# First attention: score blocks for the exponentials taken as one key tile by one query tile of all four heads, with head copies written by transfers inside SBUF

**Trace summary.** The page is one execution under the profiler, slowest core; times in us unless marked ns, Lnnn a source line. Parts: engine busy times, 40 slices in busy tenths (PEclk is TensorE's granted clock), DMA queues, the critical chain, the costliest instruction groups (busy, mean ns, idle before and its releaser), DMA issues. The chain is left out here.

```text
span 2156.3 us, 30866 instructions
## 1 busy us (share of the span) xinstructions
PE 1700.9 (79%) x10529; PEld 1188.4 (55%) x10529; DVE 1316.4 (61%) x2471; ACT 855.8 (40%) x1319; POOL 786.0 (36%) x775
## 2 busy tenths in 40 slices
PE   3958837888898988889849588437659999999475
PEld 3637735444444444444436377325537888888354
DVE  5524445766666666666255244569787666663796
ACT  2313413455555555555523144123223444444232
POOL 2564533533443334333125645313213333334132
PEclk9979975899999999999959799769869999999798
DMA  5121220000000000000041222300010000000000
GB/s 208 34 65 56 77 105 14 1 1 1 1 1 1 1 1 1 1 1 1 1 167 34 65 57 75 107 11 0 0 41 1 1 0 0 0 0 2 0 0 40
DMA packets 36309, 63.14 MB, mean 29 GB/s; under 512 B 7556, under 2 KB 27972, under 8 KB 35140
## 3 DMA queue, kind: packets, MB, share of 16 engines
q1 hardware_dynamic: 27492, 43.70, 6.1%
q0 software_dynamic: 8704, 17.97, 2.5%
HBM read 41.60 MB, written 29.64 MB: 33 GB/s over the span
## 5 line engine op out<-in xcount | busy, mean ns | idle before, releaser
L1732 DVE TENSOR_REDUCE z_parts<-z_pM 128x4 f32<-128x512 f32 x576 | 378.0, 687 | 220.7 <-PE z_pM L1470 157.8
L1649 ACT ACTIVATE z_Pr<-z_pE 128x1024 f32<-128x1024 f32 (+3 forms) x384 | 305.5, 811 | 248.8 <-PE z_pE L1497 246.6
L1470 PE MATMUL z_pM<-z_K,z_Q 128*128 128x512 f32 x576 | 238.8, 454 | 15.2 <-DVE z_parts L1732 7.4
L1838 POOL TENSOR_SCALAR z_K<-z_K,k_headmask 128x512 fp32r<-128x512 f32 x124 | 191.4, 1563 | 126.1 <-DVE z_K L1722 126.1
L1497 PE MATMUL z_pE<-z_Q,z_K 128*128 128x512 f32 (+3 forms) x768 | 231.1, 383 | 0.9 <-ACT z_Pr L1649 0.6
L1329 POOL TENSOR_TENSOR a_pm<-a_Pn,k_mask 128x512 f32<-128x512 f32 x128 | 132.3, 1058 | 271.4 <-PE a_pT L1167 153.2
L1497 PEld LDWEIGHTS z_pE<-z_Q,z_K 128*128 128x128 f32 x768 | 129.9, 189 | 135.3 <-issue 91.3
L1845 POOL TENSOR_SCALAR_AFFINE_SELECT z_Pr<-z_Pr 128x512 f32<-128x512 f32 x128 | 81.2, 634 | 327.8 <-ACT z_Pr L1649 327.8
L415 POOL DMA_INDIRECT slot_results<-m_yq,m_xq x144 | 137.9, 957 | 147.0 <-ACT m_yq L597 125.0
L1510 PE MATMUL z_pO<-z_Pr,z_V 128*9 128x512 f32 (+3 forms) x1536 | 159.7, 488 | 9.5 <-ACT z_oT L1635 9.4
L1470 PEld LDWEIGHTS z_pM<-z_K,z_Q 128*128 128x128 f32 x576 | 108.5, 193 | 81.5 <-DVE z_parts L1732 67.9
(11 more groups left out here) (281 smaller groups left out, 3753.3 us busy)
## 6 DMA issues: line engine op xcount, KB each, us to landing
slot_rows<-in_c_pad SPq DMA_DIRECT2D x2, 4680.0 KB, 22.4
m_xq<-slot_rows SPq DMA_DIRECT2D x36, 260.0 KB, 2.9
m_raw<-in_gu SPq DMA_DIRECT2D x2, 2048.0 KB, 8.5
m_XN<-slot_results SPq DMA_DIRECT2D x8, 512.0 KB, 6.6
m_raw<-slot_results SPq DMA_DIRECT2D x8, 512.0 KB, 7.2
slot_results<-m_yq,m_xq POOLq DMA_INDIRECT x144, 2.2
k_X<-in_x SPq DMA_DIRECT2D x1, 2048.0 KB, 7.4
s_w<-in_w SPq DMA_DIRECT2D x2, 1024.0 KB, 10.0
```

What stands on the lines that cost most here:

```text
L1470: last = mm(pM[n % 2][:, :].rearrange("p (h k) -> p h k", h=4), Q[G % RING][:, qt * P:(qt + 1) * P], K[G % RING][:, :, kb * P:(kb + 1) * P ...
L1649: a.activation(Pr[j % 4][:, h0:h0 + 2, lo:512], pE[e % 2][:, :, lo:512], ACT.Exp, scale=DH0 ** -0.5).then_inc(exp_done, 1)
L1732: v.tensor_reduce(parts[:, qt, kb, :], pM[n % 2][:, :].rearrange("p (h k) -> p h k", h=4), AX.X, ALU.max).then_inc(maxed, 1)
L1838: g_.tensor_scalar(K[G % RING][:, h, c], K4[:, c].bitcast(F32), headmask[:, h:h + 1], None, ALU.mult).then_inc(k_masked, 1)
```

**Starting point.**

| what | value |
|---|---|
| time, median of 3 runs | 2158.64 us (2156.45 to 2166.47) |
| time of the profiled execution | 2158.08 us |
| its span | 2156.3 us |
| TensorE matmuls in flight | 1700.9 us (79%) |
| VectorE busy | 1316.4 us (61%) |
| ScalarE busy | 855.8 us (40%) |
| GpSimd busy | 786.0 us (36%) |
| mean granted TensorE clock | 0.911 of full speed |
| attention's exponential units, first to last | 399.3 to 1065.6 us |

**Task.**

```python
x = x + 0.5 * _L0_ffn_ref(_layernorm(x), ...)      # experts
x = x + _L0_attn_ref(_layernorm(x), Wqkv, Wout, bout)
x = x + 0.5 * _L0_ffn_ref(_layernorm(x), ...)      # experts again
...
def _L0_attn_ref(x, Wqkv, Wout, bout):             # 16 heads of 8 features
    q, k, v = map(merge_heads, jnp.split(x @ Wqkv.T, 3, axis=-1))
    dots = jnp.einsum('bhid,bhjd->bhij', q, k) * dh ** (-0.5)
    dots = jnp.where(causal_mask, -jnp.inf, dots)
    out = jnp.einsum('bhij,bhjd->bhid', jax.nn.softmax(dots, axis=-1), v)
    return out.transpose(0, 2, 1, 3).reshape(b, t, d) @ Wout.T + bout
```

**Patch.** Exponential units become pairs of 128-query tiles of all four heads against one key tile: the keys' tile with all heads is the loaded side, and the moving side is a query copy with one head's rows in each of four blocks (`QM`). The head copies of keys (`KM`) and queries are cleared once and then written by SyncE's transfers from SBUF to SBUF; GpSimd's masking goes away. There are 20 units in a turn in place of 24, and the places of the other work are given anew. The value projections of the stage's head move into the first maxima; some clearing moves from VectorE to GpSimd; `keep_busy` issues matmuls whose results are not read, in the attention's head and ahead of the routed part of both expert stages. Smaller edits are left out below (buffers that share space, waits that follow the new numbers).

```diff
+def keep_busy(nc, C, bank, n):
+    for _ in range(n):
+        nc.tensor.matmul(bank, C["identb"][:, :], C["after_query"][:, :], start=True, stop=True, skip_group_check=True)
...
                 pe.wait_ge(owners_ready, 1)
+                pe.wait_ge(h_ready, ND)
+                keep_busy(nc, C, gu[0][:, 0, :], 80)
...
-        Q = [s.sb(f"Q{u}", [P, SEQ0], F32R) for u in range(RING)]
-        K = [s.sb(f"K{u}", [P, 4, SEQ0], F32R) for u in range(RING)]
-        K4 = s.sb("K4", [P, SEQ0], F32R)
-        high = [s.sb(f"high{u}", [P, 512], F32R) for u in range(2)]
+        Q = [s.sb(f"Q{u}", [P, SEQ0], F32R) for u in range(2)]
+        QK = [s.sb(f"QK{u}", [P, SEQ0], F32R) for u in range(RING)]
+        KM = [s.sb(f"KM{u}", [P, 4, SEQ0], F32R) for u in range(2)]
+        QM = [s.sb(f"QM{u}", [P, 4, SEQ0 // 2], F32R) for u in range(2)]
+        high = s.sb("high", [P, 512], F32R)
...
-        NE, NJ = 24, 12
-        def unit(e):
-            j = e // 2
+        NJ, EU = 12, []
+        for j in range(NJ):
             half, kt = (0, j) if j < 4 else (1, j - 4)
-            return j, half, kt, 2 * (e % 2), max(0, kt - 4 * half) * P
-        cost = [2 * (512 - unit(e)[4]) + 200 for e in range(NE)]
+            for q in range(max(0, kt - 4 * half), 4, 2):
+                EU.append((j, half, kt, q, min(2, 4 - q)))
+        NE, NE0 = len(EU), sum(1 for u in EU if u[1] == 0)
+        FIRST_OF = [min(e for e in range(NE) if EU[e][0] == j) for j in range(NJ)]
+        LAST_OF = [max(e for e in range(NE) if EU[e][0] == j) for j in range(NJ)]
+        cost = [2 * EU[e][4] + 1 for e in range(NE)]
         issued = [-(-NM * sum(cost[:e + 1]) // sum(cost)) for e in range(NE)]
-        AT_M1, AT_O1, AT_K, AT_FIN, AT_O0, AT_Q, AT_M0 = 2, 6, (8, 10), (12, 13), 15, (17, 21), 19
+        AT_V = [LAST_OF[j] + (4 if j == 4 else 3) for j in range(NJ)]
+        AT_TAKE = (AT_V[3] + 1, AT_V[NJ - 1] - NE + 1)
+        AT_M1, AT_O1, AT_K, AT_FIN, AT_O0, AT_Q, AT_M0 = 1, 4, (6, 9), (8, 11), 12, (14, 18), 16
...
             @block.sync
             def _(sp):
                 sp.dma_start(raw, d["qkv_w"]).then_inc(loaded, 16)
-                sp.dma_start(Wt.wo[:, :], d["wout"]).then_inc(wo_loaded, 16)
-                sp.dma_start(Wt.bo[:, :], d["bout"].to_broadcast([P, D])).then_inc(wo_loaded, 16)
+                sp.dma_start(bo, d["bout"].to_broadcast([P, D])).then_inc(bo_loaded, 16)
+                def spread_keys(G, c, done):
+                    for h in range(4):
+                        r = slice(32 * h, 32 * h + 32)
+                        sp.dma_start(KM[G % 2][r, h, c].bitcast(F32), QK[G % RING][r, c].bitcast(F32)).then_inc(done, 16)
+                def spread_queries(G, half):
+                    need(sp, m_kept, 2 * G + half + 1)
+                    need(sp, st_ready, NE * (G - 1) + (NE if half else NE0))
+                    for h in range(4):
+                        r = slice(32 * h, 32 * h + 32)
+                        sp.dma_start(QM[half][r, h, :].bitcast(F32), Q[G % 2][r, half * 512:half * 512 + 512].bitcast(F32)).then_inc(q_masked[half], 16)
+                sp.wait_ge(zeroed, 1)
+                for half in range(2):
+                    sp.wait_ge(split_done, 1 + 2 * half)
+                    spread_keys(0, slice(half * 512, half * 512 + 512), k_first if half else k_masked[0])
+                sp.wait_ge(zeroed, 4)
+                spread_queries(0, 0)
+                sp.wait_ge(split_done, 6)
+                spread_keys(1, slice(0, SEQ0), k_masked[1])
+                for G in range(NG):
+                    spread_queries(G, 1)
+                    if G + 2 < NG:
+                        sp.wait_ge(split_done, 4 * (G + 2) + 2)
+                        sp.wait_ge(sm_ready, NM * (G + 1))
+                        spread_keys(G + 2, slice(0, SEQ0), k_masked[G % 2])
+                    if G + 1 < NG:
+                        spread_queries(G + 1, 0)
+                sp.wait_ge(pv_done, NJ * (NG - 1) + NJ - 3)
+                sp.dma_start(wo, d["wout"]).then_inc(wo_loaded, 16)
...
-                    last = mm(pM[n % 2][:, :].rearrange("p (h k) -> p h k", h=4), Q[G % RING][:, qt * P:(qt + 1) * P],
-                              K[G % RING][:, :, kb * P:(kb + 1) * P], start=True, stop=(kb < qt), skip_group_check=True)
+                    last = mm(pM[n % 2][:, :].rearrange("p (h k) -> p h k", h=4), Q[G % 2][:, qt * P:(qt + 1) * P],
+                              KM[G % 2][:, :, kb * P:(kb + 1) * P], start=True, stop=(kb < qt), skip_group_check=True)
...
                 def exp_unit(G, e):
-                    j, half, kt, h0, lo = unit(e)
-                    if e == 0:
-                        need(pe, m_kept, 2 * G + 1)
-                    if e == 8:
-                        need(pe, m_kept, 2 * G + 2)
+                    j, half, kt, q, n = EU[e]
+                    if e in (0, NE0):
+                        need(pe, q_masked[half], 64 * (G + 1))
                     if G == 0 and e < 2:
                         need(pe, xl_ready, NW)
                         need(pe, v_kept, NW)
                     need(pe, exp_done, NE * G + e - 1)
-                    for h in (h0, h0 + 1):
-                        last = mm(pE[e % 2][:, h - h0, lo:512], K[G % RING][:, h, kt * P:(kt + 1) * P],
-                                  Q[G % RING][:, half * 512 + lo:half * 512 + 512], start=True, stop=True)
+                    for i in range(n):
+                        last = mm(pE[e % 2][:, i, :].rearrange("p (h c) -> p h c", h=4), QK[G % RING][:, kt * P:(kt + 1) * P],
+                                  QM[half][:, :, (q + i) * P:(q + i + 1) * P], start=True, stop=True, skip_group_check=True)
                     last.then_inc(st_ready, 1)
...
-                        if e in (1, 3) and G > 0:
-                            values(G - 1, 10 + e // 2)
-                        if e % 2 and e >= 5:
-                            values(G, (e - 5) // 2)
+                        for j in range(NJ):
+                            if AT_V[j] == e:
+                                values(G, j)
+                            if AT_V[j] - NE == e and G > 0:
+                                values(G - 1, j)
                 pe.wait_ge(ready, 3)
+                keep_busy(nc, C, pM[1][:, :], 24)
                 pe.wait_ge(w_low, 1)
-                turn_rows(0)
-                for w in range(1, NW):
+                for w in range(NW):
                     turn_rows(w)
-                    project_values(w - 1)
+                    keep_busy(nc, C, pM[1][:, :], 2)
                     if w in (4, 5):
+                        need(pe, xl_ready, NW // 2)
                         need(pe, split_done, w - 4)
                         project(0, FIRST[w - 4])
-                project_values(NW - 1)
+                pe.wait_ge(xl_ready, NW)
                 pe.wait_ge(split_done, 2)
                 project(0, FIRST[2])
                 for n in range(NM):
                     max_unit(0, n)
+                    if n % 4 == 1 and n // 4 < NW:
+                        project_values(n // 4)
...
-                        j, half, kt, h0, lo = unit(e)
+                        j, half, kt, q, n = EU[e]
                         need(act, st_ready, NE * G + e + 1)
-                        if e % 2 == 0:
+                        if e == FIRST_OF[j]:
                             need(act, pv_done, NJ * G + j - 3)
-                        a.activation(Pr[j % 4][:, h0:h0 + 2, lo:512], pE[e % 2][:, :, lo:512], ACT.Exp, scale=DH0 ** -0.5).then_inc(exp_done, 1)
+                        a.activation(Pr[j % 4][:, :, q * P:(q + n) * P].rearrange("p h (q c) -> p q h c", c=P),
+                                     pE[e % 2][:, 0:n, :].rearrange("p q (h c) -> p q h c", h=4), ACT.Exp, scale=DH0 ** -0.5).then_inc(exp_done, 1)
                         if e == AT_M1:
...
-                def mask_first(half):
-                    c = slice(half * 512, half * 512 + 512)
-                    need(act, split_done, 3 if half else 1)
-                    for h in (2, 3):
-                        a.activation(K[0][:, h, c], K4[:, c].bitcast(F32), ACT.Copy, scale=headmask[:, h:h + 1]).then_inc(k_masked, 1)
...
-                v.memset(parts[:, :, :, :], -BIG).then_inc(ready, 1)
-                v.memset(pO[:, :], 0.0).then_inc(ready, 1)
-                v.memset(mw[:, :, :, :].bitcast(F32), 0.0).then_inc(ready, 1)
-                emit_norm_statistics(nc, C, dve, std_ready, var_ready, step, 0, mv, std, rstd, tmp, measured=True)
+                emit_norm_statistics(nc, C, dve, std_ready, var_ready, step, 0, mv, std, rstd, tmp, measured=True,
+                                     meanwhile=lambda: v.memset(pO[:, :], 0.0).then_inc(ready, 1))
...
-                def mask(G, half):
-                    c = slice(half * 512, half * 512 + 512)
-                    need(pool, split_done, 4 * G + half + 1 if G else 1 + 2 * half)
-                    need(pool, st_ready, NE * (G - RING + 1))
```

(112 more changed lines are left out.)

6 lines of the change are left out of this document (2 added, 4 removed).

**Estimate beforehand.** It took TensorE's order, stopped by hand-offs to ScalarE and VectorE, to set the loop's pace, with no engine full. From 2158.6 us it took 21 (loop), 8 (expert stages) and 8 (head), giving 2121 us, range 2085 to 2150 us.

**After the run.** Change in run time: +0.37%.

The changed kernel takes 2170.71 us (median of 30 runs, 2162.34 to 2179.86), the kernel before 2164.03 us (30 runs, 2152.68 to 2170.64). The ratio, which goes by the means, is 1.0037, 95% interval 1.0026 to 1.0048: a little slower, by 6.7 us between the medians and 8 us by the ratio. The profiled execution of the changed kernel took 2169.61 us, with a span of 2167.9 us; that of the kernel before had 2156.3 us.

The account below looks back on a forecast made before the run.

Parts of the forecast that it names:

- 21 us in the attention's loop: First attention's main loop: fewer exponential matmuls and units, and masking moved to transfers, save about 21 us over sixteen turns.
- 8 us in its head: Attention's head, 330 to 398 us: value projections moved into the first maxima, and dummy matmuls, shorten its 68 us by 8.
- 8 us in the two expert stages: Start of both routed parts: 80 dummy matmuls fit TensorE's 21.64 us idle time and give back about 4 us a stage.
- fewer weight loads and hand-offs I price at 1 us: Attention's loop: exponentials in 36 matmuls instead of 48 and 20 units instead of 24, priced at 1 us a turn.
- 0.3 us for GpSimd: Attention's loop: masking, 12 us a turn, becomes transfers and causal selects come earlier; 0.3 us, since GpSimd was no limit.
- 418 us as ten turns of 41.8 us: Attention's loop, 482 to 900 us: the stretch was taken to hold ten of the sixteen turns, 41.8 us each.
- The way to slower that it named: Attention's loop: query copies land late twice a turn, TensorE waits 1.5 us each, 48 us in all, ending near 2170 us.
- The delay that it feared from the 24 dummies and GpSimd's clearing: Attention's head: 24 dummy matmuls and GpSimd's clearing may delay the first transposes; no size given.

**Why the prediction was wrong.**

The prediction was 2121 us, from 2158.6 less 21 us in the attention's loop, 8 us in its head and 8 us in the two expert stages; the kernel went from 2164.03 to 2170.71 us (ratio 1.0037).

**Main cause: the new order of TensorE's stream opens a wait that lets its clock fall.** In the loop, TensorE must wait with a key projection until VectorE has emptied the buffer that it writes. Before, a value product of 0.83 us stood ahead of that projection; the new places of the work in the stream put it behind, and the wait grew from 0.91 to 2.06 us in the thirteen turns that have it. After it, in ten of them, the granted clock was 0.50 (1.2 GHz) for 3.4 us, and such a turn took 44.27 us where its neighbour at full clock took 42.72. Ten times 1.55 us are 15.5 us; the loop as a whole went from 666.65 to 677.69 us, so all else in it gained about 4.5 us, 2.7 of them in the first turn (40.55 to 37.83 us). With this one value product put back ahead of the projection, and everything else of the change kept, the wait was 1.11 us, the clock 1.00 in every turn, the loop 658.66 us and the kernel 2153.14 us, ratio 0.9965 (0.9943 to 0.9987) to the kernel before. With the product moved behind the projection in the kernel before, and nothing else changed, the wait was 1.85 us, the loop 678.83 us and the kernel 2171.49 us, ratio 1.0061 (1.0030 to 1.0092). The Trainium skill, page TensorE: Matmul & The Clock Gate, section "HAM oscillation — how this bites in real kernels", tells of the same pattern: in a matmul loop that waits about 3 to 5 us for a DMA in every round, each wait throttles the array again and the next round starts cold. The traces show it for a shorter wait, 2.06 us, and not in every round but in ten of thirteen, with 1.55 us a turn.

**The step that failed** is the price of a turn of the loop: "fewer weight loads and hand-offs I price at 1 us", with 0.3 us for GpSimd, taken as the only effects of the new units. That the new places could lengthen TensorE's waits for other engines was put at nothing. For the matmuls the price was about right: those of the exponentials fell from 140.4 to 125.7 us in the same 418 us, which held fewer turns (339 of them in the trace at 36 a turn, against 464 at 48, so 13.3 us a turn instead of 14.5). But the change sets the places of all other work anew, and the waits listed for TensorE in the loop grew from 57.4 to 84.4 us, 15.0 of these 27 us in the wait of the main cause: a turn at full clock went from 43.13 to 42.72 us, 0.4 us, not 1.3. With the one product put back they were still 69.7 us, and the loop, all at full clock, gave 8.0 us instead of the 21 forecast, 2.9 of them in the first turn; a common turn gave 0.6 us. The largest new wait that is left, 13.7 us in all, stands at the start of a turn: the first maximum waits until VectorE has written queries whose projection now comes later in the turn before. That it takes up part of the missing 13 us is read from the traces and not shown: no run moved it. What the end of GpSimd's masking gave was not tried apart. The prediction also read 418 us as ten turns of 41.8 us; at 48 matmuls a turn the trace has 9.7, and a common turn takes 43.13 us.

**The way to slower that it named did not happen.** It was late query copies, 1.5 us at two units of each turn, which would end near 2170 us. The kernel did take 2170.71 us, but that the figures meet is chance. The copies land in 2.0 us at the median, and the loop's waits ahead of the matmuls that read them are 0.6 us in all. The loss came from a wait that the profile before already had, 0.91 us in each of thirteen turns.

**The attention's head: right in its sum.** 8 us were expected from moving the value projections into the first maxima and from dummy matmuls, and from the end of the routed experts to the first exponential it took 94.56 us instead of 104.76, 10.2 less, with the clock at 0.80 instead of 0.61. Which edit gave how much of it was not tried. The delay that it feared from the 24 dummies and GpSimd's clearing came too: the first transposes start 45.1 us after the routed experts (346.28 - 301.15) instead of 38.0 (332.55 - 294.54). Both had a part. The dummies began only when GpSimd had cleared a tile (335.98 us) and lasted until 344.03 us, 42.9 us after the routed experts, which alone is 4.9 us later; the last 2.25 us TensorE stood idle, for VectorE, which the clearing held up as the last part shows.

**The dummies of the expert stages: wrong.** 80 matmuls in TensorE's idle time ahead of the routed part were to keep its clock up and give back 4 us a stage. They do fit into the idle time, but they end 4.49 us before the first rows arrive; four transposes later the clock is at half again, and it comes back some 2 us earlier in the first stage. In the kernel before with these dummies alone the time was 2163.48 against 2163.28 us, ratio 1.0009 (0.9984 to 1.0034). The step that failed was to take a filled idle time for a clock that stays up over the rest of it. That the routed experts took 6.3 and 3.1 us longer in the profile of the changed kernel is no effect of the change that the runs could show: in the changed kernel without these dummies they took 134.43 and 142.18 us.

**What to carry to other kernels.**

Where an engine's stream is ordered by hand, read for each wait in it which work stands ahead of it and hides it; a change that renumbers the stream is priced wait by wait, not by the matmuls that it saves. A wait of TensorE that grew by 1.15 us here cost 1.55 us in a turn through the clock of the work behind it, so look at the granted clock of single turns and not of the stage. Dummy matmuls that ended 4.49 us ahead of the real work gave nothing that could be measured; any that reach up to it were not tried.

**What the runs showed of the hardware.**

The clock does not fall after each wait of the same length. After 2.06 to 2.08 us ahead of the projection it fell in ten turns of thirteen, after 1.85 or 1.86 us, with the product put behind in the kernel before, in five of thirteen, after 0.91 and 1.11 us in none. What makes the difference between turns of equal order was not tried.

A small VectorE instruction can be held up by GpSimd's clearing. In the changed kernel's head, the timeline of all engines has:

```profile
335.98 8.05 PE L291 MATMUL z_pM<-k_after_query,k_identb 128*128 128x512 bf16 x24 [34.83 <-POOL z_mw L1899]
...
338.50 3.50 POOL L1903 MEMSET z_KM<- 128x4096 f32 x1
338.64 0.19 DVE L96 TENSOR_TENSOR z_oT<-z_oT 128x32 f32<-128x32 f32 x1
338.86 6.67 DVE L99 TENSOR_SCALAR z_oT<-z_oT 128x32 f32<-128x32 f32 x1
341.95 3.54 POOL L1903 MEMSET z_QM<- 128x2048 f32 x2
...
346.28 1.01 PE L1505 MATMUL z_pE<-k_ident,z_Pr 128*128 128x128 f32 x4 [2.25 <-DVE z_Pr L1846]
```

Before, the same instruction on 32 elements took 0.18 us. Now it takes 6.67 us and ends at 345.53 us, when GpSimd's three memsets end at 345.49. In two more runs of the changed kernel, with the value product put back and without the expert dummies, it took 6.67 and 6.66 us and again ended 0.04 to 0.05 us after the last memset. All of the normalisation waits for it, and so does TensorE, whose 24 dummies were over at 344.03 us. The Trainium skill, page SBUF — State Buffer, section "SBUF: two separate sides", says that VectorE and GpSimd share a port pair as "an exclusive lock, not a bandwidth split", held for a whole instruction, and that a VectorE instruction with two inputs in SBUF contends only with a GpSimd instruction that reads SBUF. The trace agrees in the second point, since the two-input instruction of 338.64 us passed in 0.19 us beside the first memset; in the first it shows more, VectorE's instruction held up over three memsets in a row and not one. It held VectorE back by 6.5 us, but TensorE by 2.25 us at most, since the dummies kept it until 344.03 us. This is read from the trace; a run with the memsets elsewhere was not made.
